# A four-layer gated attention and mixture-of-experts kernel: layer 1's expert slots split by choice, and the next layer's keys and values made later

**Profiler page.** The page is one execution under the profiler, slowest core; times in us unless marked ns, Lnnn a source line. Parts: engine busy times, 40 slices in busy tenths (PEclk is TensorE's granted clock), DMA queues, the critical chain, the costliest instruction groups (busy, mean ns, idle before and its releaser), DMA issues.

```text
span 733.4 us, 13284 instructions
## 1 busy us (share of the span) xinstructions
PE 581.6 (79%) x3758; PEld 466.7 (64%) x3758; DVE 407.1 (56%) x1637; ACT 299.0 (41%) x736; POOL 292.8 (40%) x354
## 2 busy tenths in 40 slices
PE   5798768699947898249995899877899998954991
PEld 3466545599915567139992466644699846743991
DVE  3676654488766666302225875524488775553443
ACT  2455533144425644214442554423244335432660
POOL 3112566266620127735452110674066711172541
PEclk9989869899989987559997998757999996555996
DMA  8990011333272001112215000112133140013214
GB/s 273 210 405 2 23 37 41 70 83 88 68 234 111 2 7 39 39 45 63 67 54 155 1 1 0 33 48 66 33 85 92 53 114 1 0 39 75 61 51 122
DMA packets 56182, 54.84 MB, mean 75 GB/s; under 512 B 8200, under 2 KB 50976, under 8 KB 55056
## 3 DMA queue, kind: packets, MB, share of 16 engines
q1 hardware_dynamic: 48272, 39.75, 18.9%
q0 software_dynamic: 7840, 14.25, 6.1%
HBM read 34.99 MB, written 20.86 MB: 76 GB/s over the span
## 4 chain that ended last, share of the span: by engine, by line
PE 60%; DVE 11%; issue 8%; POOL 6%; ACT 5%; DVEq 4%; DMA 4%; SPq 1%; POOLq 0%; ACTq 0%
PE bank L861 17%; PE bank L873 11%; PE bank L698 5%; POOL slots L554 4%; PE bank L685 4%; PE bank L833 4%; PE bank L816 3%; PE bank L818 2%; DVE x L1501 2%; PE bank L849 2%; PE bank L647 2%; ACT pay L953 2%; PE bank L659 2%; DVE stat L1114 1%; PE bank L671 1%
## 5 line engine op out<-in xcount | busy, mean ns | idle before, releaser
L580 POOL DMA_INDIRECT result<-xn,row x133 | 131.0, 985 | 144.5 <-DVE row L1451 134.4
L554 POOL DMA_INDIRECT slots<-pay,pos x112 | 110.7, 989 | 65.9 <-issue 33.1
L517 POOL TENSOR_TENSOR rstd<-spread,minus_half 128x4 f32<-128x4 f32 (+1 forms) x33 | 34.2, 1035 | 212.4 <-DVE spread L1107 181.3
L861 PE MATMUL bank<-xnT,gat 128*128 128x128 f32 x808 | 110.2, 280 | 2.2 <-DVE gat L1460 2.2
L873 PE MATMUL bank<-w,hsh 128*128 (+1 forms) x752 | 107.7, 279 | 1.7 <-DVE hsh L1467 1.1
L861 PEld LDWEIGHTS bank<-xnT,gat 128*128 128x128 f32 x808 | 99.7, 194 | 3.6 <-ACT xnT L1043 2.6
L873 PEld LDWEIGHTS bank<-w,hsh 128*128 128x128 f32 x752 | 96.3, 195 | 2.6 <-issue 2.6
L698 PEld LDWEIGHTS bank<-vblk,probT 128*128 128x128 f32 x384 | 53.3, 210 | 37.7 <-ACT probT L993 25.2
L698 PE MATMUL bank<-vblk,probT 128*128 128x36 f32 x384 | 55.1, 293 | 14.2 <-ACT probT L993 11.4
L1478 DVE COPY xn<-bank 128x128 f32<-128x128 f32 x110 | 31.5, 286 | 51.7 <-PE bank L873 51.7
L1043 ACT COPY xnT<-bank 128x128 f32<-128x128 f32 x133 | 35.4, 268 | 60.2 <-PE bank L849 56.4
(11 more groups left out here) (234 smaller groups left out, 1085.9 us busy)
## 6 DMA issues: line engine op xcount, KB each, us to landing
xg<-slots SPq DMA_DIRECT2D x133, 64.5 KB
w<-in_w SPq DMA_DIRECT2D x4, 2048.0 KB, 11.9
pay<-result SPq DMA_DIRECT2D x21, 256.0 KB, 4.2
w<-in_w SPq DMA_DIRECT2D x1, 2560.0 KB, 19.4
w<-in_w SPq DMA_DIRECT2D x1, 2304.0 KB, 13.8
result<-xn,row POOLq DMA_INDIRECT x133, 2.2
slots<-zeros SPq DMA_DIRECT2D x1, 2064.0 KB, 27.4
slots<-pay,pos POOLq DMA_INDIRECT x112, 2.4
```

The source lines that it names most:

```text
L517: own(pool.tensor_tensor(rstd[:, lo:hi], spread[:, lo:hi], minus_half[:, lo:hi], ALU.pow))
L554: pool.indirect_dma_start(out=(slots1 if l == 1 else slots)[:, :], out_offset=bass.IndirectOffsetOnAxis(ap=pos[:, t, k:k + 1], axis=0), in ...
L580: pool.indirect_dma_start(out=result[:, :], out_offset=bass.IndirectOffsetOnAxis(ap=row[:, s % TURN:s % TURN + 1], axis=0), in_=ysb[:, s % ...
L861: last = pe.matmul(bank[2 + p][:, c * P:(c + 1) * P], weights[:, c * P:(c + 1) * P], xgT[:, p, :], start=True, stop=True)
```

**Starting point.**

- time, median of 3 runs: 727.24 us
- lowest and highest run: 726.75 and 727.25 us
- the profiled execution, first to last instruction (span): 733.4 us
- mean granted TensorE clock, of full speed: 0.848
- PE busy: 581.6 us, 79%
- DVE busy: 407.1 us, 55%
- ACT busy: 299.0 us, 41%
- POOL busy: 292.8 us, 40%
- POOL's 112 scatters to slots (line 554): 110.7 us, 985 to 989 ns each

**Computes.**

```python
capacity = int(CAPACITY_FACTOR * tokens / NUM_EXPERTS)      # 2048 / 8 = 256
scores = jax.nn.softmax(xf @ router_w, axis=-1)
expert_weights, top_experts = jax.lax.top_k(scores, TOP_K)
out = jnp.zeros_like(xf)
for k in range(TOP_K):
    y = _dispatch_compute(xf, top_experts[:, k].astype(jnp.int32), w1, w2, capacity)
    out = out + y * expert_weights[:, k][:, None]
```

**Modification.** The slots of layer 1 become two tensors, one for each choice, each ordered by expert and slot. A semaphore `scat_second` counts the scatters of second choices, `scat[1]` only those of first choices. In POOL's queue the second choices of groups 2 and 3 go behind the first choices of group 3; those of groups 0 and 1 stay where they were. The expert loop takes the 16 tiles of first choices, expert by expert, then the 16 of second choices; SP waits for the first choices ahead of tile 0, and for the second ones ahead of tile 16. `next_context` of layer 1 leaves the walk and stands behind it: on PE ahead of the expert loop, on ACT behind the exponentials of the router and ahead of the loading of gelu's table, on DVE behind `tables`. The zeros are written by two transfers, one for each tensor.

```diff
+SECOND = E * CAP // P
...
-        slots1 = nc.dram_tensor("slots1", [SEG * CAP, ROW], F32, kind="Internal").ap()
+        slots1 = [nc.dram_tensor(f"slots1_{k}", [E * CAP, ROW], F32, kind="Internal").ap() for k in range(2)]
...
+        scat_second = sem("scat_second")
...
               dict(combine=-9, stats=-7.5, scale=-7, tokens=-4, queries=-3, stats_r=7,
-                   scale_r=8, tokens_r=10, logits=10, pick=11, ranks=11, scatter=11, place=12, next_context=18),
+                   scale_r=8, tokens_r=10, logits=10, pick=11, ranks=11, scatter=11, place=12),
...
-                    e[s] = s // RING if engine[1] == 1 else numbers(engine[0], tab_e, s, 1, E - 1)[0]
+                    e[s] = s % SECOND // (CAP // P) if engine[1] == 1 else numbers(engine[0], tab_e, s, 1, E - 1)[0]
...
-            sp.dma_start(slots1.rearrange("(t p) d -> p t d", p=P),
-                         zeros[:].unsqueeze(1).to_broadcast([P, SEG * CAP // P, ROW])).then_inc(zero_done, 16)
+            for k in range(2):
+                sp.dma_start(slots1[k].rearrange("(t p) d -> p t d", p=P),
+                             zeros[:].unsqueeze(1).to_broadcast([P, E * CAP // P, ROW])).then_inc(zero_done, 16)
...
-                    sp.wait_ge(zero_done, 16)
-
-                sp.wait_ge(scat[l], 16 * TOPK[l] * NTILE)
+                    sp.wait_ge(zero_done, 16 * 2)
+
+                sp.wait_ge(scat[l], 16 * (1 if l == 1 else TOPK[l]) * NTILE)
...
-                    sp.dma_start(xg[:, q, :], src[bass.ds(r, P), :]).then_inc(filled[q], 16)
+                    src = slots1[s // SECOND][r:r + P, :] if l == 1 else slots[bass.ds(r, P), :]
+                    sp.dma_start(xg[:, q, :], src).then_inc(filled[q], 16)
...
+                    if l == 1 and s == SECOND:
+
+                        sp.wait_ge(scat_second, 16 * NTILE)
                     for i, r in enumerate(starts(s, min(RING, n - s))):
                         load(s + i, r)
...
                         pool.indirect_dma_start(
-                            out=(slots1 if l == 1 else slots)[:, :],
+                            out=(slots1[k] if l == 1 else slots)[:, :],
...
+                            bounds_check=(E * CAP if l == 1 else E * REGION) - 1,
+                            oob_is_err=False).then_inc(scat_second if l == 1 and k == 1 else scat[l], 16)
...
-                    *[(at["scatter"] + 2 * k + half, GROUPS, scatter_rows(k, half))
-                      for k in range(TOPK[l]) for half in range(2)]])
+                    *[(at["scatter"] + 2 * k + half, GROUPS if l != 1 or k == 0 else GROUPS[:2], scatter_rows(k, half))
+                      for k in range(TOPK[l]) for half in range(2)],
+
+                    *([(at["scatter"] + at_last, (g,), scatter_rows(1, half))
+                       for g, half, at_last in ((2, 0, 5.5), (2, 1, 6), (3, 0, 2.5), (3, 1, 3))] if l == 1 else [])])
...
                 pe.wait_ge(ld_w[l], 16 * (4 if l == 3 else 2))
+                if l == 1:
+                    next_context(l, 0)
                 rest_of_parts(l, shared, spread_tables)
...
                 exp_logits(l)
+                if l == 1:
+                    next_context(l, 0)
                 if l in (1, 3):
                     preload(ACT.Gelu_apprx_tanh if l == 1 else ACT.Gelu)
...
                 tables(l)
+                if l == 1:
+                    next_context(l, 0)
                 rest_of_parts(l, shared)
                 experts(l)
```

More of the change, by code:

```diff
@@ L395, in _ @@
             for l in range(LAYERS):
-                src = slots1 if l == 1 else slots
                 if l != 1:
@@ L416, in load @@
                         sp.wait_ge(Z["t_id"], s + (base - RING + 1))
-                    sp.dma_start(xg[:, q, :], src[bass.ds(r, P), :]).then_inc(filled[q], 16)
+                    src = slots1[s // SECOND][r:r + P, :] if l == 1 else slots[bass.ds(r, P), :]
+                    sp.dma_start(xg[:, q, :], src).then_inc(filled[q], 16)
                 def starts(first, n):
                     if l == 1:
-                        return [(first + i) * P for i in range(n)]
+                        return [(first + i) % SECOND * P for i in range(n)]
                     return numbers(mybir.EngineType.SP, tab_r, first, n, E * REGION - P)
@@ L471, in _ @@
             pool.iota(region0[:], [[REGION, E]], base=0, channel_multiplier=0, allow_small_or_imprecise_dtypes=True)
-            pool.iota(limit[:], [[CAP, 2], [2 * CAP, E]], base=CAP, channel_multiplier=0, allow_small_or_imprecise_dtypes=True)
+            pool.iota(limit[:], [[0, 2], [CAP, E]], base=CAP, channel_multiplier=0, allow_small_or_imprecise_dtypes=True)
             pool.iota(row_base[0][:], [[0, 2], [REGION // P, E]], base=0, channel_multiplier=0,
                       allow_small_or_imprecise_dtypes=True)
-            pool.iota(row_base[1][:], [[CAP // P, 2], [2 * CAP // P, E]], base=0, channel_multiplier=0,
+            pool.iota(row_base[1][:], [[0, 2], [CAP // P, E]], base=0, channel_multiplier=0,
                       allow_small_or_imprecise_dtypes=True)
@@ L551, in scatter @@
                     if l == 1 and g == 0 and k == half == 0:
-                        pool.wait_ge(zero_done, 16)
+                        pool.wait_ge(zero_done, 16 * 2)
                     for t in range(g * GT + half * GT // 2, g * GT + (half + 1) * GT // 2):
                         pool.indirect_dma_start(
-                            out=(slots1 if l == 1 else slots)[:, :],
+                            out=(slots1[k] if l == 1 else slots)[:, :],
                             out_offset=bass.IndirectOffsetOnAxis(ap=pos[:, t, k:k + 1], axis=0),
                             in_=pay[:, k, t, :], in_offset=None,
-                            bounds_check=(SEG * CAP if l == 1 else E * REGION) - 1, oob_is_err=False).then_inc(scat[l], 16)
+                            bounds_check=(E * CAP if l == 1 else E * REGION) - 1,
+                            oob_is_err=False).then_inc(scat_second if l == 1 and k == 1 else scat[l], 16)
                 return scatter
@@ L894, in _ @@
                        (at["context_nT"], (0,), context_nT)] if l == 0 else []),
-                    (at["next_context"] if l < 3 else 0, (0,) if l < 3 else (), next_context),
+                    (at.get("next_context", 0), (0,) if "next_context" in at else (), next_context),
                     (at["tokens"], GROUPS, transpose_tokens),
@@ L1359, in tables @@
                     n = TILES[1]
-                    dve.tensor_tensor(valid[:, 0:n].rearrange("p (e k j) -> p e k j", e=E, k=2),
-                                      count[:].rearrange("p (k e) -> p e k", k=2).unsqueeze(3).to_broadcast([P, E, 2, CAP // P]),
-                                      seg_at[:].rearrange("p (e k j) -> p e k j", e=E, k=2), ALU.is_gt)
+                    dve.tensor_tensor(valid[:, 0:n].rearrange("p (s j) -> p s j", s=SEG),
+                                      count[:].unsqueeze(2).to_broadcast([P, SEG, CAP // P]),
+                                      seg_at[:].rearrange("p (s j) -> p s j", s=SEG), ALU.is_gt)
                     dve.drain()
```

**Forecast.** Layer 1's expert loop was taken to wait for POOL's row of sixteen scatters and the first load. Terms: -7.64 us and zeros, 727.24 - 7.7 = 719.5 us; range 717.0 to 723.3.

**Outcome.** The kernel now needs 0.86% less time.

The changed kernel takes 718.69 us (median of 11 runs, 716.0 to 723.96); beside it the kernel before took 726.19 us (median of 11). The two medians differ by 7.5 us. The ratio is 0.9914, with a 95% interval of 0.9887 to 0.9941, which is 6.2 us, or 4.3 to 8.2, of 726.19. The forecast was 719.5 us, 7.7 less than before.

What follows compares the result with a forecast made beforehand.

Steps and rivals of the forecast that it cites:

- Backlog and four scatters: POOL ahead of layer 1's expert loop: group 3's fourth scatter 7.64 us earlier, 2.54 from backlog, 5.10 from moved second choices.
- POOL beside `kblk`: Group 1's two long scatters beside DVE's products: 0 net taken, ends 1.0 us gained and 1.0 us lost.
- If it is `kblk`: Case on POOL: moving it frees 1.02 us ahead of group 3's chain and charges about as much in the new place.
- The load: SP's first tile load, now beside second-choice writes: landing and load stay 2.23 and 1.80 us; 0 taken, 0.4 us for the range.
- The clock: Expert loop starts at the lower clock, which rises 6.6 us after the first transpose, as before; risen at once saves about 3.3.
- Covers: Slack hiding moved work: keys and values 2.4 us on DVE, 7 on PE; result 0 and tile 16's load wait at no cost.
- Taking it away earns nothing on the path by itself: Moving layer 2's keys and values from ahead of group 3's statistics on DVE gains nothing, except through POOL; 0.6 us of cover.
- Blocked: Rival: POOL's scatters stop for the 2.50 us of `kblk`; 721.0 us, or 722.4 with further losses; chance 0.14.
- Slower: Rival: POOL's second choices delay results beyond about 9 us free of charge; 732 us at 4 us per scatter; chance 0.04.

Runs made afterwards that it cites:

- the split alone: The change with layer 2's keys and values left at step 18 as before, only the two regions and scatter order new: 719.71 us, ratio 0.9891 to the kernel before.
- the keys alone twice: The kernel before with only layer 2's keys and values moved behind layer 1's routing, measured twice: 727.62 us, ratio 1.0005, then ratio 1.0024.
- twelve matmuls: The change plus twelve matmuls on constants on PE between the keys and values and the expert loop: 720.62 us, ratio 0.9901 to the kernel before.
- twenty matmuls: The change with twenty matmuls on constants on PE ahead of the expert loop: 717.28 us in one run; two further kernels combined them with other edits.

**Why the prediction was right.**

- **Backlog and four scatters, 7.64 us.** Right, and shown: the split alone gives 8.21 us to SP's first load, as much as the whole change, and 7.41 to the first transpose. What it has above 7.64 is that one scatter of group 1 was long there and not two, 0.5 us.
- **POOL beside `kblk`, 0 net.** It was 0.4 gained, inside the range, and the mechanism is the one that the prediction named with "If it is `kblk`": group 1's long scatters went, so POOL's roots for group 3 came at 10.78 us behind group 1's numbers instead of 11.79, 1.01 earlier (the 1.0 kept as an end of the range), and 0.08 + 0.53 of it was paid back by the third and fourth deciding scatters. The forecast charged 1.0. Against the split alone, where one of the long scatters went without the move, the move costs 0.1. (The 985 to 989 ns in the table of the profile before are means; single scatters took 964 to 1502.)
- **The load, 0 with 0.4 kept.** This term was too small, and the trace of the change hides it: the first load's time to the transpose grew from 1.94 to only 2.12 us there. From SP's first load to DVE's first row numbers, which wait for it, it is 1.83 to 1.86 us in the three traces where POOL writes nothing beside it (before, and the keys alone twice), and 2.01 to 2.63 in the nine where it writes second choices. So the load costs 0.2 to 0.8 us, and the change's trace shows the least. The bound came from "2.2 to 2.4 us at the median", but the earlier trace rows give 2.2 as the least, 2.4 as the median and 5.4 as the most. The second tile came 0.91 us after the first, a term the sum did not have.
- **So the sum:** 7.64 + 1.01 - 0.08 = 8.57 at the last deciding scatter's start (8.60 measured), less 0.49 up to SP's load and 0.18 from there: 7.93. That two errors of opposite sign, 0.4 gained on POOL and 0.2 lost in the load, leave the sum within 0.3 us of the forecast is in part luck: with a load as in the other traces it would have been 7.3 to 7.9.
- **The clock.** Taken as the same 6.6 us, it was 4.4, and the loop was 0.9 us shorter. That is not shown to come from the change. In the traces without matmuls on constants the clock rose 4.4 to 6.5 us after the first transpose where keys and values stand ahead of the loop (six traces), and 5.8 and 6.6 us after it where they do not (two). The loop's length follows it: 64.95 us at 4.4, 65.0 at 4.8, 65.5 at 5.8, 65.8 at 6.5.
- **Covers.** Keys and values: 3.34 us of cover on DVE were measured, 2.4 forecast. Result 0 at 321.39: no wait, as forecast. No load is late at tile 16: after the second tile PE's timeline shows no wait for a load in the rest of the loop.
- **A sentence too short.** "Taking it away earns nothing on the path by itself" leaves out that with the old order the row of sixteen scatters starts earlier with group 2's numbers: 1.65 and 1.72 us in two traces (the runs show nothing of it). In the changed kernel that goes into POOL's wait, as the prediction said.
- **The rivals.** "Blocked" is out: 0.6 us and not 2.5. "Slower" needs a first result more than some 6.5 us late, not 9; here it comes 1.1 us after its copy, against 0.9 before.
- **Runs and trace.** The layer is 8.83 us shorter in the trace; 0.9 of it is the loop of single executions, as said. The runs give 7.5 by the medians and 6.2 by the ratio, with an interval of 4.3 to 8.2, which holds the 7.93 to the first transpose. The prediction also took the trace before as 0.8% long, "too little to scale the terms"; that was harmless, since its terms stand ahead of the stages in which that trace took longer.

**What to carry to other kernels.**

When a consumer waits for a row of transfers on one in-order queue, ask which of them its first piece of work needs, and put the others behind; the gain is the backlog ahead of the last needed one, and the limit is how late the queue's next user (here the result writes) may become. Work moved off a critical engine earns only what lies beyond the next bound, so measure each part alone: 7.41 and 1.65 us gave 7.93, not 9.06. Measure it at several points of the path, too: here the parts are told apart at the start of the load, and the load's own scatter blurs them behind it. Compare stretches from a point that neither kernel touches, not spans, when single executions differ by more than the change.

**What the runs showed of the hardware.**

- Beside the four `kblk` products with two SBUF inputs, a scatter that began in their first half microsecond ended 1.53 to 1.55 us after their start, whenever it began: from 0.07 us on it took 1.46 us (before), from 0.25 1.28, from 0.40 1.14, from 0.48 or 0.49 1.05 to 1.07 (eight traces in all). POOL's and DVE's timelines of the second of these, with the keys and values moved alone:

```profile
309.72 1.28 POOL L554 DMA_INDIRECT slots<-pay,pos  x1 [0.30 <-issue]
...
309.47 2.50 DVE L1205 TENSOR_TENSOR kblk<-kT,headmask 128x512 f32<-128x512 f32 x4 [1.25 <-ACT kT L929]
```

- From 0.61 on one took 0.97 (the split alone), from 1.18 on 0.98 (layer 0). From 1.84 to 1.89 on it took 1.50 or 1.51, in all nine traces that have one there (before: 291.56 against 289.72; after: 309.35 against 307.51). With one SBUF input no scatter was long, in three traces; those began at 0.47 to 0.50 and 1.74 to 1.77. Why these points count was not tried.
- A load of a first tile beside POOL's scatters took 0.2 to 0.8 us longer to reach DVE than without them (2.01 to 2.63 us in nine traces, 1.83 to 1.86 in three).
- The clock that twelve matmuls had raised was at 0.50 again by 318 us; between lay a gap of 1.64 us on PE, one transpose and another gap of 0.49. With twenty matmuls, and gaps of 0.33 us at most on PE up to the first tiles (three kernels), it stayed up.
- In layer 2 the clock fell to 0.50 for ten us in which PE was busy 9.82, in one of two executions of the same kernel; in the ten us before, PE had been busy 8.87.
